# A new order of the steps in the repeated block of an attention kernel

## The chip, the cores and the metric

The kernel runs on one core of one Trainium2 chip. The metric is the device time of one execution in microseconds. Before the change the median of three runs is 2043.42 us (2042.2 to 2047.28).

## What is computed

Four layers follow one another on an input of 4 x 1024 tokens of width 128: attention, a gated feed-forward layer, a state-space layer and another feed-forward layer, each with a residual and a layer norm. Only the attention is touched by the change:

```python
b, n, _ = x.shape            # 4, 1024, 128
h, dk, dv = (16, 64, 64)
q = (x @ Wq + bq).reshape(b, n, h, dk).transpose(0, 2, 1, 3)
k = (x @ Wk + bk).reshape(b, n, h, dk).transpose(0, 2, 1, 3)
v = (x @ Wv + bv).reshape(b, n, h, dv).transpose(0, 2, 1, 3)
scores = jnp.einsum('bhqd,bhkd->bhqk', q / jnp.sqrt(jnp.float32(dk)), k)
allowed = half_causal_allowed(n)   # rows of the first half see the first half, others are causal
attn = jax.nn.softmax(jnp.where(allowed, scores, -jnp.inf), axis=-1)
out = jnp.einsum('bhqk,bhkd->bhqd', attn, v)
out = out.transpose(0, 2, 1, 3).reshape(b, n, h * dv)
return out @ Wo
```

## The kernel before

The attention is worked off in 32 repeats, one for each batch and pair of heads. In each repeat c = 0 stands for the first 512 queries and c = 1 for the second 512; j counts blocks of 128 keys. All engines run through the same list of steps, each doing its own part of a step, so that the list sets the order of the work on every engine. The list of the repeated block is written out by hand as `PAIR` and read into `MID`. `START` and `END` frame the 32 repeats; the first repeat uses `FIRST` (MID without the steps that belong to the repeat before), the last one `LAST`, a list of its own. The other 30 use MID, most of them two to a pass of a hardware loop.

The steps are these. A number -1 ahead means that the step belongs to the repeat before.

- `unit n` (n = 0 to 3): the keys (n even) or queries (n odd) of one half of the tokens for the next repeat. TensorE makes three matmuls of 512 columns (lines 487 to 489) into the bank `pj`, ScalarE rounds and stores the high part (line 414), VectorE the low part (line 637), which frees the bank.
- `values h`: eight matmuls of 128 columns (line 496) into `pj`, read by VectorE (line 643).
- `max c n`: two matmuls of queries and keys (line 525), with a mask behind them if c = 1 and n is odd (line 504, four small matmuls); VectorE takes the maximum (line 651). `fold` (line 656) joins the partial maxima, once in a repeat.
- `turn c`: a transpose of the maxima on TensorE into `pj` (line 538), which VectorE writes out as `mx` (line 665).
- `score c j`: eight matmuls in four pairs, one for each of two heads (lines 550, 552, 554, 556), with a mask if c = 1 and j is 4 or more. ScalarE takes the exponentials of both heads (line 433) and GpSimd adds them up (line 364).
- `pv c j`: the weighting of the values with the exponentials (line 571) into the bank `po`; `drain` copies it out on ScalarE (line 447).
- `sum c`: the sums of the exponentials over the keys (line 583) into `pj`. ScalarE takes logarithm and exponential for the reciprocal (lines 439, 441), then `invert` refines it on VectorE (lines 671, 675), which frees `pj`. `scale` multiplies on GpSimd (line 372), and SP sends the result out.
- `split`: GpSimd splits the weights of a later repeat into high and low parts (lines 336 to 344).

Three places are shared. The bank `pj` takes units, values, turns and sums in the order of the list, each waiting for the semaphore `pj_free` of the one before. Scores and maxima take turns in a ring of three pairs of banks (`RING = 3`, `ring_free`). The exponentials go round four slots (`ESLOTS = 4`); the exponentials of a score wait until the weighting four places back is done. Order of the waits and slots is worked out from the list by `turn`, `ring_slot` and `ring_before`, so they follow when the list changes.

On TensorE, the matmuls of scores, maxima and masks have 64 rows and 128 columns of the array (the profile writes 64\*128), those of units, values and turns 128\*128, those of weightings and sums 128\*64.

Of the kernel before, what the change touches and what calls it, by code (L numbers as in the profile page):

```python
# [63 lines left out]
def attention_and_gated(nc, xT, wpk, ident, masks, pick, ot_d, following, x_tok, scales, s3, y_d):  # L64
# [26 lines left out]


    PAIR = """
        score 0 0, unit 0, max 1 6, max 1 7, score 0 1, pv -1 6, fold, pv -1 7, drain -1, unit 1, score 0 2, pv 0 0, turn 1
        score 0 3, score 1 0, sum -1, pv 0 1, pv 0 2, pv 0 3, invert -1, max 0 0, drain 0, score 1 1, unit 2, scale -1
        score 1 2, max 0 1, score 1 3, unit 3, pv 1 0, pv 1 1, values 0, max 0 2, max 1 0, split, max 0 3, pv 1 2, sum 0
        pv 1 3, invert 0, max 1 1, score 1 4, score 1 5, scale 0, turn 0, pv 1 4, pv 1 5, max 1 2, max 1 3, score 1 6
        values 1, score 1 7, max 1 4, max 1 5
    """

    def read(text):
# [2033 lines left out]
def program(nc, x_tok, xT, wpk, masks, pick, wo, w_in, w_hid, w_out, scales, s3, w_proj, taps, conv, w_x, w_dt, a_log,  # L2135
            w_mix, sel, w1, w2, b1, b2, ident, out):

    ot_d = nc.dram_tensor("attended", [CHUNKS, P, PAIRS, BANK], F32, kind="Internal").ap()
    y_d = nc.dram_tensor("after_gated", [CHUNKS, P, TILES, P], F32, kind="Internal").ap()
    z_d = nc.dram_tensor("after_mixer", [CHUNKS, P, TILES, P], F32, kind="Internal").ap()  # L2140
    with ExitStack() as ctx:
        given = GatedInputs(nc, ctx, ot_d, x_tok, wo, w_in, w_hid, w_out)
        attention_and_gated(nc, xT, wpk, ident, masks, pick, ot_d, given, x_tok, scales, s3, y_d)
    mixer_and_ternary(nc, y_d, w_proj, taps, conv, w_x, w_dt, a_log, w_mix, sel, ident, z_d, w1, w2, b1, b2, out)
# [79 lines left out]
```

## Time and profile before

| what | value |
|---|---|
| median of three runs | 2043.42 us |
| the profiled execution | 2043.29 us |
| its span | 2041.5 us |
| TensorE, matmuls | 1885.0 us, 92% of the span |
| VectorE | 1365.9 us, 67% |
| GpSimd | 1279.1 us, 63% |
| ScalarE | 937.6 us, 46% |

The span goes from the first to the last instruction of the profiled execution. The repeats of the attention run from about 28 us to about 1100 us. Times of single instructions count from the start of the span. PE is TensorE, PEld its weight loads, DVE VectorE, ACT ScalarE, POOL GpSimd. A matmul's end is modelled and matmuls overlap, so their starts say more than their lengths: the time of a step on TensorE is taken here from its first start to the first start of the next step.

### The profile page before, as it was taken

What the parts mean: (1) busy time and instruction counts of PE and PEld (TensorE: products, weight loads), DVE (VectorE), ACT (ScalarE), POOL (GpSimd) and SP (SyncE); (2) the same over time, 40 slices, a digit from 0 to 9 for tenths busy, and PEclk for the clock granted to TensorE, in tenths of its full rate; (3) what the DMA queues carried; (4) which work ended last, traced back from release to release, by engine and by line L of the source; (5) the groups of instructions that cost most, each with busy time, mean ns of one, the idle gap of its engine ahead of it and who ended that gap; (6) DMA issues with size and microseconds to landing.
All of it is one profiled execution on the core that took longest, in us unless ns stands there. A gap on an engine that the chain in (4) does not pass through costs nothing. (4 is left out here: it accounts for less than half of the span.)

```text
span 2041.5 us, 31785 instructions
## 1 busy us (share of the span) xinstructions
PE 1885.0 (92%) x10738; PEld 1112.7 (55%) x10738; DVE 1365.9 (67%) x1706; ACT 937.6 (46%) x1145; POOL 1279.1 (63%) x830
## 2 busy tenths in 40 slices
PE   7999999999999999999997999999479898888787
PEld 4555555555555555555554788787344453534346
DVE  5656566666666666666564344444389999999998
ACT  3455545545454545454544222332365646455334
POOL 5677777777777776767675222222056877768664
PEclk9999999999999999999999999999779999999899
DMA  2301010101010101010110212110334443344431
GB/s 97 121 32 47 31 46 31 46 31 46 31 46 31 46 31 46 31 46 31 46 63 16 93 57 98 51 51 10 100 115 147 143 156 135 134 142 166 146 103 62
DMA packets 49143, 148.20 MB, mean 73 GB/s; under 512 B 6274, under 2 KB 7042, under 8 KB 47684
## 3 DMA queue, kind: packets, MB, share of 16 engines
q1 hardware_dynamic: 49092, 147.55, 20.8%
q8 instruction: 28, 0.46, 0.1%
q14 instruction: 23, 0.19, 0.0%
HBM read 124.20 MB, written 23.33 MB: 72 GB/s over the span
## 5 line engine op out<-in xcount | busy, mean ns | idle before, releaser
L364 POOL TENSOR_TENSOR a_acc<-a_acc,a_e 128x1024 f32<-128x1024 f32 (+3 forms) x256 | 502.0, 1961 | 89.3 <-ACT a_e L433 77.9
L433 ACT ACTIVATE a_e<-a_bank 128x1024 f32<-128x1024 f32 (+3 forms) x384 | 345.8, 918 | 335.2 <-PE a_bank L556 180.3
L1644 POOL TENSOR_TENSOR m_hc<-m_hs,m_cs 128x1024 f32<-128x1024 f32 x128 | 302.1, 2370 | 155.2 <-DVE m_hs L2033 108.9
L571 PE MATMUL a_bank<-a_e,a_v 128*64 128x512 f32 (+3 forms) x1536 | 334.6, 549 | 0.4 <-ACT a_e L433 0.2
L2033 DVE TENSOR_TENSOR_SCAN m_hs<-m_pa,m_pb 128x1024 f32<-128x1024 f32 x128 | 292.4, 2285 | 8.2 <-issue 2.4
L651 DVE TENSOR_REDUCE a_part<-a_bank 128x2 f32<-128x1024 f32 (+3 forms) x256 | 252.2, 1017 | 55.0 <-PE a_bank L525 54.9
L364 POOL TENSOR_TENSOR a_acc<-a_e 128x1024 f32<-128x1024 f32 x64 | 153.2, 2394 | 208.7 <-ACT a_e L433 208.7
L1893 PE MATMUL m_py<-m_hc,m_idf 128*128 128x512 f32 x512 | 245.7, 604 | 0.0
L1676 ACT ACTIVATE m_pa<-m_dt,m_av 128x1024 f32<-128x1024 f32 x128 | 144.4, 1145 | 145.1 <-DVE m_hs L2033 144.6
L571 PEld LDWEIGHTS a_bank<-a_e,a_v 128*64 128x64 f32 x1536 | 95.8, 136 | 166.6 <-issue 110.3
L833 POOL TENSOR_SCALAR f_ah<-f_act 128x512 fp32r<-128x512 f32 x96 | 68.3, 711 | 160.5 <-ACT f_act L905 138.2
L550 PE MATMUL a_bank<-a_qh,a_kh 64*128 64x512 f32 (+3 forms) x768 | 168.7, 435 | 0.1
L651 DVE TENSOR_REDUCE a_nmc<-a_bank 128x2 f32<-128x1024 f32 x128 | 155.9, 1219 | 13.1 <-PE a_bank L525 13.0
L1881 PE MATMUL m_pb<-m_xs,m_sl 128*128 128x512 f32 x256 | 98.8, 468 | 67.5 <-DVE m_hs L2033 67.0
L2026 DVE TENSOR_TENSOR m_pb<-m_pb,m_dtx 128x1024 f32<-128x1024 f32 x128 | 154.6, 1208 | 4.0 <-PE m_pb L1881 3.8
L1086 DVE TENSOR_TENSOR f_al<-f_act,f_ah 128x512 fp32r<-128x512 f32 x96 | 68.0, 708 | 127.0 <-POOL f_ah L833 127.0
L1893 PEld LDWEIGHTS m_py<-m_hc,m_idf 128*128 128x128 f32 x512 | 99.8, 195 | 83.3 <-issue 71.9
L552 PE MATMUL a_bank<-a_ql,a_kh 64*128 64x512 f32 (+3 forms) x768 | 143.1, 368 | 0.0
L556 PE MATMUL a_bank<-a_mx,a_onr 64*128 64x512 f32 (+3 forms) x768 | 143.0, 368 | 0.0
L554 PE MATMUL a_bank<-a_qh,a_kl 64*128 64x512 f32 (+3 forms) x768 | 142.9, 368 | 0.0
L525 PE MATMUL a_bank<-a_kh,a_qh 64*128 64x512 f32 (+3 forms) x768 | 136.3, 418 | 1.5 <-ACT a_qh L414 0.8
L671 DVE TENSOR_TENSOR a_bank<-a_bank,a_inv 128x512 f32<-128x512 f32 x64 | 44.8, 700 | 124.8 <-ACT a_inv L441 124.8
(213 smaller groups left out, 3310.5 us busy)
## 6 DMA issues: line engine op xcount, KB each, us to landing
m_cs<-readout_rows SPq DMA_DIRECT2D x128, 512.0 KB, 3.7
a_xb<-in_xT SPq DMA_DIRECT2D x32, 512.0 KB, 4.1
attended<-a_ots SPq DMA_DIRECT2D x64, 256.0 KB, 2.0
f_ot<-attended SPq DMA_DIRECT2D x8, 2048.0 KB, 7.8
a_w<-in_wpk SPq DMA_DIRECT2D x32, 257.0 KB, 2.7
a_e<-in_xT SPq DMA_DIRECT2D x4, 512.0 KB, 8.0
f_xt<-in_x_tok SPq DMA_DIRECT2D x8, 256.0 KB, 7.6
f_raw<-in_w_hid SPq DMA_DIRECT2D x2, 1024.0 KB, 8.8
```

The source lines that it names most:

```text
L364: pool.tensor_tensor(acc[:, c, :, lo:BANK], before[:, :, lo:BANK], e[:, slot, :, lo:BANK], ALU.add).then_inc(add_done, 1)
L433: act.activation(e[:, slot, :, lo:BANK], ps[:, at, :, lo:BANK], ACT.Exp).then_inc(s_free, 1)
L550: pe.matmul(ps[:, at, h, lo:BANK], kh[rows, slot, keys], qh[rows, slot, queries], start=True, stop=False)
L552: pe.matmul(ps[:, at, h, lo:BANK], kh[rows, slot, keys], ql[rows, slot, queries], start=False, stop=False)
L556: m = pe.matmul(ps[:, at, h, lo:BANK], onr[rows, :], mx[rows, queries], start=False, stop=not diag)
L571: m = pe.matmul(po[h * DK:(h + 1) * DK, lo:BANK], v[:, slot, j, h * DK:(h + 1) * DK], e[:, exp_no(0, c, j) % ESLOTS, h, lo:BANK], start=(j ...
L651: dve.tensor_reduce(dst, pm[:, :, 0:width], AX.X, ALU.max, negate=True).then_inc(mx_free, 1)
L1644: pool.tensor_tensor(hc[:, s % HC, :], hs[:, s % HS, :], cs[:, s % CS, :], ALU.mult).then_inc(hc_done, 1)
L1676: act.activation(pa[:, s % PA, :], dt[:, b % 2, c, :], ACT.Exp, scale=av[:, c * NS + n:c * NS + n + 1]).then_inc(a_done, 1)
L1893: m = pe.matmul(py[:, half_of(half)], idf[:, :], hc[:, s % HC, half_of(half)], start=False, stop=(n == NS - 1))
L2026: dve.tensor_tensor(pb[:, s % PB, :], pb[:, s % PB, :], dtx[:, b % 2, c, :], ALU.mult).then_inc(px_done, 1)
L2033: dve.tensor_tensor_scan(hs[:, s % HS, :], pa[:, s % PA, :], pb[:, s % PB, :], 0.0, ALU.mult, ALU.add).then_inc(scan_done, 1)
```

## The change

The list `PAIR` is written in another order. The steps in it are the same 46 steps of TensorE, the same eight of the other engines; nothing else in the kernel changes. MID and FIRST follow from it; START, LAST and END stay.

```diff
     PAIR = """
-        score 0 0, unit 0, max 1 6, max 1 7, score 0 1, pv -1 6, fold, pv -1 7, drain -1, unit 1, score 0 2, pv 0 0, turn 1
-        score 0 3, score 1 0, sum -1, pv 0 1, pv 0 2, pv 0 3, invert -1, max 0 0, drain 0, score 1 1, unit 2, scale -1
-        score 1 2, max 0 1, score 1 3, unit 3, pv 1 0, pv 1 1, values 0, max 0 2, max 1 0, split, max 0 3, pv 1 2, sum 0
-        pv 1 3, invert 0, max 1 1, score 1 4, score 1 5, scale 0, turn 0, pv 1 4, pv 1 5, max 1 2, max 1 3, score 1 6
-        values 1, score 1 7, max 1 4, max 1 5
+        unit 0, pv -1 6, pv -1 7, drain -1, max 1 6, max 1 7, score 0 0, unit 1, score 0 1, score 0 2, score 0 3
+        max 0 0, fold, unit 2, pv 0 0, pv 0 1, turn 1, pv 0 2, pv 0 3, sum -1, max 0 1, invert -1, score 1 0
+        score 1 1, score 1 2, max 0 2, unit 3, max 0 3, drain 0, score 1 3, score 1 4, values 0, pv 1 0, sum 0
+        max 1 0, scale -1, split, max 1 4, invert 0, score 1 5, pv 1 1, pv 1 2, score 1 6, max 1 3, max 1 2, turn 0
+        pv 1 3, pv 1 4, pv 1 5, values 1, max 1 5, max 1 1, scale 0, score 1 7
     """
```

`pv -1 6` and `pv -1 7` are the last two weightings of the repeat before, `sum -1` its second sum.

## Rows read from the trace of the kernel before

**Rows 1.** Windows view, 600 to 700 us: busy us (count) by engine, clock, DMA share, GB/s:

```profile
600.00:700.00 100.00, 100.00 (x710) 54.22 (x712) 62.19 (x75) 50.29 (x66) 72.42 (x49) 1.00 0.12 39
```

**Rows 2.** Instructions of line 656, 95 to 1000 us: durations ns, first and last start:

```profile
L656 DVE TENSOR_REDUCE a_nmc<-a_part x27: 172/174/176, 101.2 to 974.0; 128x8 f32<-128x16 f32 x27
```

**Rows 3.** Timeline of TensorE: start us, us busy, line, operation, count:

```profile
605.08 0.39 PE L556 MATMUL a_bank<-a_mx,a_onr 64*128 64x512 f32 x2
605.39 1.08 PE L571 MATMUL a_bank<-a_e,a_v 128*64 128x512 f32 x4
606.40 0.33 PE L538 MATMUL a_bank<-a_idf,a_nmc 128*128 128x128 f32 x1
606.66 0.50 PE L550 MATMUL a_bank<-a_qh,a_kh 64*128 64x512 f32 x2
607.00 0.40 PE L552 MATMUL a_bank<-a_ql,a_kh 64*128 64x512 f32 x2
...
607.46 0.39 PE L556 MATMUL a_bank<-a_mx,a_onr 64*128 64x512 f32 x2
607.70 0.40 PE L550 MATMUL a_bank<-a_qh,a_kh 64*128 64x512 f32 x2
```

**Rows 4.** Timeline of TensorE's weight loads at the same place:

```profile
606.66 0.19 PEld L550 LDWEIGHTS a_bank<-a_qh,a_kh 64*128 64x128 f32 x2
606.77 0.19 PEld L552 LDWEIGHTS a_bank<-a_ql,a_kh 64*128 64x128 f32 x2
```

**Rows 5.** Timeline of TensorE around masks (line 504):

```profile
625.57 0.29 PE L504 MATMUL a_bank<-a_mkb 64*128 64x128 bf16 x4
625.67 0.42 PE L550 MATMUL a_bank<-a_qh,a_kh 64*128 64x384 f32 x2
625.93 0.34 PE L552 MATMUL a_bank<-a_ql,a_kh 64*128 64x384 f32 x2
...
626.46 0.29 PE L504 MATMUL a_bank<-a_mkb 64*128 64x128 bf16 x4
626.68 0.33 PE L538 MATMUL a_bank<-a_idf,a_nmc 128*128 128x128 f32 x1
```

**Rows 6.** Timeline of all engines at two ends of a repeat:

```profile
631.89 0.38 ACT L433 ACTIVATE a_e<-a_bank 128x256 f32<-128x256 f32 x1 [1.21 <-PE a_bank L504]
632.14 0.29 PE L504 MATMUL a_bank<-a_mkb 64*128 64x128 bf16 x4
632.41 0.50 PE L550 MATMUL a_bank<-a_qh,a_kh 64*128 64x512 f32 x2
...
665.75 0.29 PE L504 MATMUL a_bank<-a_mkb 64*128 64x128 bf16 x4
665.93 0.50 PE L550 MATMUL a_bank<-a_qh,a_kh 64*128 64x512 f32 x2
```

**Rows 7.** Timeline of all engines, values 1 of a repeat: matmuls and reader:

```profile
629.97 1.16 PE L496 MATMUL a_bank<-a_w,a_xb 128*128 128x128 f32 x8
631.16 0.69 DVE L643 TENSOR_TENSOR a_v<-a_bank,a_w 128x512 f32<-128x512 f32 x1 [0.16 <-PE a_bank L496]
```

**Rows 8.** Timeline of all engines, unit 1: first matmul and last reader:

```profile
603.38 0.50 PE L487 MATMUL a_bank<-a_xh,a_wh 128*128 x1
605.10 0.75 DVE L637 SCALAR_TENSOR_TENSOR a_ql<-a_bank,a_w,a_qh 128x512 fp32r<-128x512 f32 x1 [0.21 <-ACT a_qh L414]
```

**Rows 9.** Timeline of all engines, sum 0: matmuls and last reader:

```profile
622.48 1.03 PE L583 MATMUL a_bank<-a_acc,a_ones 128*64 128x512 f32 x4
625.58 0.69 DVE L675 SCALAR_TENSOR_TENSOR a_rs<-a_bank,a_inv 128x512 f32<-128x512 f32 x1
```

**Rows 10.** Timeline of all engines: exponentials of score 0 2:

```profile
605.51 1.02 ACT L433 ACTIVATE a_e<-a_bank 128x1024 f32<-128x1024 f32 x1 [0.44 <-PE a_bank L556]
```

**Rows 11.** Page, costliest groups: busy us, mean ns, idle before:

```profile
L651 DVE TENSOR_REDUCE a_nmc<-a_bank 128x2 f32<-128x1024 f32 x128 | 155.9, 1219 | 13.1 <-PE a_bank L525 13.0
```

**Rows 12.** Waits view, 129 to 1035 us: total us, times, longest us:

```profile
PEld a_bank L525 <- issue: 38.0, 54, 0.8
```

## Prediction

> **What bounds the kernel now.** I read the windows first, then TensorE in order of time, then the waits. In the attention part TensorE is busy for the whole of a 100 us window at full clock, while VectorE, ScalarE and GpSimd have 38, 50 and 28 us to spare [rows 1]. So the order of TensorE's steps sets the time, and the other engines only matter where a step waits for them. One repeat (one batch and pair of heads) takes (974.0 - 101.2) / 26 = 33.57 us [rows 2]. MID, the list that changes, runs 30 times and FIRST, derived from it, once.
>
> A busy TensorE still has seams. Three shapes of matmul follow each other: scores and maxima use 64 rows x 128 columns (call them A), units, values and turns 128 x 128 (B), weightings and sums 128 x 64 (C). Inside a run of one shape a pair of 512-column matmuls starts every 0.24 us (607.46 to 607.70). Before another shape the pair takes 0.31 us (605.08 to 605.39), and the first pair after it 0.34 us (606.66 to 607.00) [rows 3]. A change of shape thus costs about 0.08 + 0.10, say 0.2 us. The loads show why: at 606.66 the load starts with its own matmul, while the next group's load (606.77) starts 0.23 us ahead of its matmul at 607.00 [rows 3, 4]. A mask (line 504) costs 0.10 us when a score follows and 0.22 us when another shape follows; the pair after a mask takes 0.26 us though it has only 384 columns [rows 5].
>
> **What the change does, part by part.**
>
> No instruction is added or removed in MID, so each step keeps its price and only neighbours and waits count.
>
> *Fewer changes of shape.* Going round the old list once, the shape changes 23 times; round the new one 21 times (both have six runs of weightings and sums; the runs of projections or turns between others fall from 17 openings of A or B to 15). Two fewer at 0.2 us: -0.40 us a repeat.
>
> *Masks.* Of eight masks, six were followed by their own shape and two by another; now it is five and three. One slow pair after a mask goes, worth about 0.1, and one mask becomes dearer beyond the change of shape by 0.02 to 0.05: -0.04 us, counted from rows 5.
>
> *The end of a repeat.* Score 0 0 reuses the bank that score 1 7's exponentials read. They end at 631.89 + 0.38 = 632.27, and score 0 0 starts at 632.41, 0.27 us after a mask that elsewhere costs 0.10; at the other end it is 0.18 [rows 5, 6]. Mean excess (0.17 + 0.08) / 2 = 0.13. In the new order unit 0, two weightings and two maxima (2.4 us) stand between the two scores, so this wait goes: -0.13 us. It also gives 632.41 - 632.27 = 0.14 us as the time from a release to a matmul, used below.
>
> Together -0.57; adding the 46 steps one by one in their new neighbourhood gives 33.01 us, which is -0.56. I take -0.56.
>
> *What becomes late.* I placed the new steps on TensorE by running sums and checked each wait. One bank serves all units, values, sums and turns. Unit to unit or turn: the bank is free 605.10 + 0.75 - 603.38 = 2.47 us after the unit starts [rows 8]. Unit 2 to turn 1 is now 0.89 + 0.91 + 0.96 = 2.76 us; with 0.14 for the release the slack is 0.15. Unit 0 to unit 1 has 3.46, unit 1 to unit 2 4.1. Sum to next user: 625.58 + 0.69 - 622.48 = 3.79 us [rows 9]. Sum -1 to unit 3 is 4.40 us, but max 0 1 now stands ahead of invert -1 on VectorE, and its reduction (1.22 us [rows 11], ready 0.2 us after its matmuls) holds VectorE 0.3 us past the point where invert could begin: slack 0.2. Sum 0 to turn 0 has 5.7.
> Values to next user: 631.16 + 0.69 - 629.97 = 1.88 us [rows 7]. Values 0 to sum 0 is now values 1.09 + pv 1 0 0.91 = 2.00 us (before, maxima, a weighting and more lay between). With 0.14 for the release, sum 0 is ready 0.02 us late and its load is no longer ahead: 0.1 us, bounds 0 and 0.3.
> Exponentials have four slots; scores and maxima share three pairs of banks. The exponentials of score 1 4 reuse the slot that pv 1 0 reads, and pv 1 0 now comes after score 1 4. So they start at the end of pv 1 0 (1.08 us [rows 3]), plus 0.1 to 0.2 for the release, and take 1.02 [rows 10]; score 1 5 needs their bank 2.34 to 2.44 us after pv 1 0 starts and its place is at 0.91 + 0.96 + 0.34 + 0.23 = 2.44. On top of sum 0's delay that costs 0 to 0.2; I take 0.07. Three exponentials after score 1 0 (0.93 apart at best against 0.92 for a score) leave score 1 3 about 0.1 of slack, at no cost.
> At the loop's edge unit 0 comes right after the branch with its counters; no row shows this, the nearest are the ends above (0.27 with the wait in it). I take 0.03, bounds 0 and 0.81, the longest idle time of the loads that nothing but issue explains [rows 12].
> GpSimd gets its second sums, scale and split later; it has 28% spare [rows 1]. Its last add now ends some 1.8 us into the next repeat, while the slot is wanted at 7.4. Split ends about 3.4 us before unit 0 wants the weights. SP's queue waits later in send, as scale 0 moves to the repeat's end; its next load follows some 3 us into the repeat and is used by split 24 us later, so nothing is paid.
>
> Sum: -0.56 + 0.10 + 0.07 + 0.03 = -0.36 us a repeat, times 31 = -11.2 us. The seams to START and LAST, which stay as they are: 0, plus or minus 1. Against the profiled execution (2043.29 us; its span 2041.5), which lies 0.1 us under the median of 2043.42: 2043.3 - 11.2 = 2032.
>
> **The skill against the rows.** The Trainium skill, TensorEngine Tiling (Array Packing), Key Properties, says that changing the tiling mode drains TensorE. In the rows the weighting at 605.39 starts 0.08 us before the score's last pair ends (605.08 + 0.39) [rows 3], so not all of it is drained. With a full drain a change would cost 0.39 - 0.24 + 0.10 = 0.25 instead of 0.2 and the sum would be 3 us lower, 2029.
>
> **Rivals.**
> 1. *All new waits are hidden.* Then the whole -0.56 stays: 31 x 0.56 = 17.4, 2026. For it: all the slacks above are within 0.1 us of zero. Against: two of them are used at once.
> 2. *The new waits cost more*: sum 0 and score 1 5 together 0.25 to 0.5 (their upper bounds) instead of 0.17. Then -0.28 to -0.03 a repeat, 2035 to 2042. For it: turn 1 and score 1 3, which I put at nothing, have only 0.15 and 0.1 of slack.
> 3. *Changes of shape are free*: then only the end of the repeat gains, 31 x 0.13 = 4, and the waits cost 31 x 0.2 = 6: 2045. The mechanism: loads run ahead of running matmuls whatever the shape. The row with the load at 606.66 speaks against it [rows 4].
> The Trainium skill, TensorE: Matmul & The Clock Gate, Step-by-step, says that weight loads are pulled ahead of running matmuls when row groups don't conflict or the background buffer is free; taken without exception it would give this rival, and the rows at each change of shape contradict it.
> 4. *Slower: the head of the repeat.* Unit 0 follows score 1 7 and two short maxima, whose 128-column groups give TensorE's sequencer little lead, and needs counters, three waits and an address from the loop register first. If it starts 0.81 us late in each repeat [rows 12], 31 x 0.81 = 25 less 12.1 (the sum without the 0.03): 13 us slower, 2056. It decides from 12.1 / 31 = 0.39 us a repeat. Against: the two ends seen lose only 0.18 and 0.27 in all [rows 6].
>
> **How the numbers follow.** Forecast (2028 to 2035): 0.64. Rival 1: 0.10. Rival 2: 0.15. Rival 3: 0.04. Rival 4: 0.07. A measurement of this kernel tells about 0.3%, 6.1 us, from no change: faster means below 2037.3. That is the forecast, rival 1 and half of rival 2, 0.81; same, the rest of rival 2 and rival 3, 0.12; slower, rival 4, 0.07. The range takes the forecast, rival 1 and most of rival 2: 2026 to 2040.
>
> **What would show it.** The instructions of line 656 should be 33.2 us apart. The first pair after a mask at score 0 0 should no longer wait. Sum 0 (line 583) should start 2.1 us after values 0 (line 496), score 1 5 about 2.5 to 2.6 after pv 1 0, turn 1 2.76 after unit 2. Unit 0 should start 0.69 us after score 1 7. I am wrong if the spacing of the repeats stays at 33.5 (changes of shape are free, or the bank of the projections takes all back), and then the waits of lines 583, 550 and 487 for VectorE and ScalarE tell which.

## The result and the profile after

The changed kernel takes 2027.8 us (median of four runs, 2027.13 to 2028.49) against 2045.35 us of the kernel before measured beside it (2042.2 to 2048.14). The ratio is 0.9913 with a 95% interval of 0.9901 to 0.9925, 17.6 us less. The forecast was 2032 with a range of 2026 to 2040 and 11.2 us less: right in direction and inside the range, more than a third short in size. It lies 0.2 us below the 2028 to 2035 that had been given 0.64.

The head of the page and its row of TensorE; then the windows view of the same 100 us as in [rows 1] (busy us and count of TensorE, its loads, VectorE, ScalarE, GpSimd, then clock, DMA share, GB/s); then the instructions of line 656, one a repeat, which answer to [rows 2]:

```profile
span 2025.5 us, 31813 instructions
PE 1871.9 (92%) x10738; PEld 1128.4 (56%) x10738; DVE 1361.1 (67%) x1706; ACT 936.4 (46%) x1145; POOL 1278.6 (63%) x830
```

```profile
600.00:700.00 100.00, 100.00 (x722) 55.99 (x720) 62.44 (x76) 50.09 (x66) 74.11 (x50) 1.00 0.12 39
```

```profile
L656 DVE TENSOR_REDUCE a_nmc<-a_part x28: 164/165/167, 103.5 to 992.7; 128x8 f32<-128x16 f32 x28
```

TensorE is still busy all of the time and the others still have slack; what changed is how far apart the repeats are: (992.7 - 103.5) / 27 = 32.93 us, 0.64 less than the 33.57 of [rows 2]. Thirty repeats of MID make 19.1 us of it. The profiled span fell by only 16.0 us. What lies outside the 30 repeats (span less 30 spacings) took 2041.5 - 1007.1 = 1034.4 us before and 2025.5 - 987.9 = 1037.6 after. The run of the same kernel further down shows that this part varies without the change.

The place of sum 0 in the timeline (start us, us busy, engine, line, operation, tiles, count), which I had marked as late:

```profile
641.60 1.16 PE L496 MATMUL a_bank<-a_w,a_xb 128*128 128x128 f32 x8
642.68 1.08 PE L571 MATMUL a_bank<-a_e,a_v 128*64 128x512 f32 x4
642.79 0.69 DVE L643 TENSOR_TENSOR a_v<-a_bank,a_w 128x512 f32<-128x512 f32 x1 [0.88 <-PE a_bank L496]
643.61 1.08 PE L583 MATMUL a_bank<-a_acc,a_ones 128*64 128x512 f32 x4
643.96 1.02 ACT L433 ACTIVATE a_e<-a_bank 128x1024 f32<-128x1024 f32 x1 [2.27 <-PE a_bank L571]
644.62 0.73 PE L525 MATMUL a_bank<-a_kh,a_qh 64*128 64x512 f32 x4
645.19 0.34 PE L550 MATMUL a_bank<-a_qh,a_kh 64*128 64x384 f32 x2
```

The eight matmuls of values 0 are read by VectorE until 642.79 + 0.69 = 643.48. Sum 0 starts at 643.61, 2.01 us after values 0 and 0.13 us after that reading, and takes 1.01 us until the next step; in a run of its shape with its load ahead it would start at 643.59 and take 0.96. Together 0.07 us are lost here. The exponentials of score 1 4 start at 643.96, 1.28 us after pv 1 0 (its 1.08 and 0.20 for the release), and end at 644.98. Score 1 5 starts at 645.19, right where the two maxima ahead of it leave off (644.62 + 0.34 + 0.23); it loses nothing.

Two ends of a repeat, which answer to [rows 6]:

```profile
621.39 0.29 PE L504 MATMUL a_bank<-a_mkb 64*128 64x128 bf16 x4
621.61 0.50 PE L487 MATMUL a_bank<-a_xh,a_wh 128*128 x1
...
654.33 0.29 PE L504 MATMUL a_bank<-a_mkb 64*128 64x128 bf16 x4
654.55 0.50 PE L487 MATMUL a_bank<-a_xh,a_wh 128*128 x1
654.66 0.39 ACT L433 ACTIVATE a_e<-a_bank 128x256 f32<-128x256 f32 x1 [5.17 <-PE a_bank L504]
655.45 0.76 PE L571 MATMUL a_bank<-a_e,a_v 128*64 128x256 f32 x6
```

Score 1 7's mask is followed by unit 0 after 0.22 us at both ends, the price of a mask at a change of shape [rows 5], whether the loop branches there or not. The exponentials of score 1 7 end at 654.66 + 0.39 = 655.05, and the weighting that follows unit 0 is due at 655.45. Nothing waits for them any more.

### The profile page after: what moved, and what is told of

It is laid out like the page before. It is cut to its first block and busy times, and to the rows that moved or that the text cites. A ratio compares the mean times of both kernels' runs of the same rounds, so it can differ in the third digit from the quotient of the medians.

```text
span 2025.5 us, 31813 instructions
## 1 busy us (share of the span) xinstructions
PE 1871.9 (92%) x10738; PEld 1128.4 (56%) x10738; DVE 1361.1 (67%) x1706; ACT 936.4 (46%) x1145; POOL 1278.6 (63%) x830
## 5 line engine op out<-in xcount | busy, mean ns | idle before, releaser
L433 ACT ACTIVATE a_e<-a_bank 128x1024 f32<-128x1024 f32 (+3 forms) x384 | 339.4, 919 | 362.8 <-PE a_bank L504 181.1
L525 PE MATMUL a_bank<-a_kh,a_qh 64*128 64x512 f32 (+3 forms) x768 | 153.3, 434 | 1.1 <-ACT a_qh L414 0.8
L550 PE MATMUL a_bank<-a_qh,a_kh 64*128 64x512 f32 (+3 forms) x768 | 153.1, 396 | 0.9 <-ACT a_e L433 0.6
L905 ACT ACTIVATE f_act<-a_bank,f_sc 128x512 f32<-128x512 f32 x64 | 44.2, 691 | 174.7 <-PE a_bank L954 149.3
```

The lines of the kernel that those rows point to most:

```text
L433: act.activation(e[:, slot, :, lo:BANK], ps[:, at, :, lo:BANK], ACT.Exp).then_inc(s_free, 1)
L525: m = pe.matmul(pm[:, h, 0:width], qh[rows, slot, c * BANK + t * P:c * BANK + (t + 1) * P], kh[rows, slot, k * BANK:k * BANK + width], sta ...
L550: pe.matmul(ps[:, at, h, lo:BANK], kh[rows, slot, keys], qh[rows, slot, queries], start=True, stop=False)
```

## The experiments

All experiments are orders of the same 46 steps of TensorE. For each, the spacing of line 656 tells more than the time, since it doesn't contain what varies outside the repeats. The span of the profiled execution stands with each time; the fence right below it is the row of line 656 (count, first and last start). The first two runs change the kernel before, the others the changed kernel. Step times that stand without a row are means over the repeats between 95 and 1000 us of the trace, from a step's first start to that of the next step.

**One step of the kernel before moved: does the end of the repeat alone give its share?**

```diff
-        score 0 0, unit 0, max 1 6, max 1 7, score 0 1, pv -1 6, fold, ...
+        unit 0, max 1 6, max 1 7, score 0 0, score 0 1, pv -1 6, fold, ...
```

> The kernel before with one step moved: score 0 0 stands behind max 1 7 instead of ahead of unit 0. The shape still changes 23 times in a repeat; only the wait of score 0 0 for the exponentials of score 1 7 at the end of a repeat loses its ground. Theory (that wait cost 0.13 us a repeat): the spacing of line 656 falls from 33.57 to 33.44 us and the time by 31 x 0.13 = 4 us, to 0.998 of before. Rival (the whole gain comes from fewer changes of shape): spacing 33.57, time unchanged.

Measured: 2080.43 us (four runs), ratio 1.0171 (1.0148 to 1.0194); span 2077.4 us.

```profile
L656 DVE TENSOR_REDUCE a_nmc<-a_part x26: 172/174/176, 102.2 to 968.6; 128x8 f32<-128x16 f32 x26
```

The spacing is (968.6 - 102.2) / 25 = 34.66 us, 1.09 more than before. Both theories missed. The timeline of one repeat shows a wait that neither had:

```profile
618.09 0.73 PE L525 MATMUL a_bank<-a_kh,a_qh 64*128 64x512 f32 x4
619.15 0.50 PE L550 MATMUL a_bank<-a_qh,a_kh 64*128 64x512 f32 x2 [0.20 <-DVE a_part L651]
619.67 2.35 DVE L651 TENSOR_REDUCE a_part<-a_bank 128x2 f32<-128x1024 f32 x2
620.94 0.50 PE L550 MATMUL a_bank<-a_qh,a_kh 64*128 64x512 f32 x2 [0.60 <-DVE a_part L651]
```

Four maxima, max 1 4 to max 1 7, now follow each other in the ring of three pairs of banks. Two maxima with a mask behind the second take 0.67 us in the kernel before; here the first row (max 1 6 and max 1 7, begun at 618.09) is followed by score 0 0 only at 619.15, because its bank holds max 1 5's result and VectorE reaches it late; score 0 1 starts at 620.94, 1.79 us after score 0 0 instead of 1.02 (a score behind a mask, followed by its own shape), when the first of the two reductions that begin at 619.67 is over (2.35 / 2 = 1.18 us). So score 0 0 ahead of unit 0 was no accident: it gave VectorE a microsecond to empty the ring. The changed order gets that time from unit 0 and the two weightings ahead of max 1 6. The experiment says nothing on the wait it was made for. Nor could it have shown a gain: the mask of max 1 5 now stands ahead of unit 0, another shape, and takes 0.22 us, about as much as the 0.27 and 0.18 that mask and wait took together [rows 6].

**The same question asked without a run of maxima.**

```diff
-        ... pv 1 4, pv 1 5, max 1 2, max 1 3, score 1 6
-        values 1, score 1 7, max 1 4, max 1 5
+        ... pv 1 4, pv 1 5, max 1 3, max 1 2, score 1 6
+        score 1 7, values 1, max 1 4, max 1 5
```

> The kernel before with score 1 7 ahead of values 1 (and max 1 3 ahead of max 1 2, so that the bank of score 1 7 is free in time): still 23 changes of shape and as many masks at the end of a run, but the exponentials of score 1 7 end 1.1 us sooner before the next repeat's score 0 0. This isolates the wait at the end of a repeat, which the run with score 0 0 behind the maxima replaced by another one. Theory (that wait costs 0.13 us a repeat): spacing of line 656 33.57 - 0.13 = 33.44 us, time 4 us lower, 0.998 of before. Rival (the excess at the end of a repeat belongs to the loop's branch and counters, not to the exponentials): spacing 33.5 to 33.57, and alternating repeats keep different lengths.

Measured: 2044.13 us (ten runs), ratio 0.9994 (0.9984 to 1.0004), a difference that can't be told from none; span 2042.6 us.

```profile
L656 DVE TENSOR_REDUCE a_nmc<-a_part x27: 172/175/176, 102.0 to 974.1; 128x8 f32<-128x16 f32 x27
```

The spacing is (974.1 - 102.0) / 26 = 33.54, only 0.03 below [rows 2]: the theory's 33.44 is missed, and by the spacing alone the rival (the loop's branch) would stand. TensorE in order of time, at the mask of score 1 6 and at the end of the repeat, with VectorE's reductions of max 1 3 and max 1 2 ahead of them:

```profile
629.61 1.82 DVE L651 TENSOR_REDUCE a_part<-a_bank 128x2 f32<-128x512 f32 x2 [1.45 <-PE a_bank L504]
630.16 0.30 PE L504 MATMUL a_bank<-a_mkb 64*128 64x128 bf16 x4
630.35 0.33 PE L550 MATMUL a_bank<-a_qh,a_kh 64*128 64x128 f32 x2
...
632.68 0.29 PE L504 MATMUL a_bank<-a_mkb 64*128 64x128 bf16 x4
632.77 0.48 PE L550 MATMUL a_bank<-a_qh,a_kh 64*128 64x512 f32 x2
```

Score 0 0 (632.77) now starts 0.09 us after the mask, and 0.10 at the next end of a repeat (666.23 to 666.33), against 0.27 and 0.18 in [rows 6]. The wait at the end of a repeat is gone at both kinds of end: max 1 5 and score 0 0 together take 0.15 us less. The branch had a part in it: in the kernel before, repeats that end with the branch are 33.61 us long and the others 33.52. Here, with the same branch, the lengths no longer alternate (33.52 to 33.56), as they would by the rival. So the branch adds 0.09 where score 0 0 waits for the exponentials, and nothing where it doesn't.

The rest of the run gave 0.11 of it back, in a wait of its own. Score 1 7 takes over the bank of max 1 3 and starts 0.19 us after the mask of score 1 6, 0.05 us after VectorE's first reduction is over, in every repeat; where the same step follows a mask without such a wait, in the changed kernel, it starts after 0.10 us. So the term is confirmed at its place, at 0.15 for 0.13, and the total of this run alone would have hidden it.

**Four changes of shape put back into the changed kernel.**

```diff
-        max 0 0, fold, unit 2, pv 0 0, pv 0 1, turn 1, pv 0 2, pv 0 3, sum -1, max 0 1, invert -1, score 1 0
+        fold, unit 2, pv 0 0, max 0 0, pv 0 1, turn 1, pv 0 2, max 0 1, pv 0 3, sum -1, invert -1, score 1 0
```

> The changed kernel with max 0 0 moved between pv 0 0 and pv 0 1, and max 0 1 between pv 0 2 and pv 0 3: 25 changes of shape instead of 21, and no new late wait. Theory (0.2 us for a change of shape): the spacing of line 656 rises from 32.93 by 4 x 0.2 = 0.8 to 33.73 us, the time by 31 x 0.8 = 25 us against the changed kernel, 2053, 1.004 of before. Rival (changes of shape cost nothing and the gain is all in the waits): spacing 32.93, time as the changed kernel, 0.991 of before.

Measured: 2048.33 us (ten runs), ratio 1.0018 (1.0007 to 1.0028); span 2043.2 us.

```profile
L656 DVE TENSOR_REDUCE a_nmc<-a_part x27: 164/165/166, 100.8 to 975.3; 128x8 f32<-128x16 f32 x27
```

The spacing is (975.3 - 100.8) / 26 = 33.63, 0.70 above the changed kernel. That is 0.175 for each of the four, where 0.2 was expected; the rival, at 32.93, is out. The split is in TensorE's timeline:

```profile
607.62 1.08 PE L571 MATMUL a_bank<-a_e,a_v 128*64 128x512 f32 x4
608.63 0.51 PE L525 MATMUL a_bank<-a_kh,a_qh 64*128 64x512 f32 x2
609.07 1.08 PE L571 MATMUL a_bank<-a_e,a_v 128*64 128x512 f32 x4
610.08 0.33 PE L538 MATMUL a_bank<-a_idf,a_nmc 128*128 128x128 f32 x1
```

The lone maximum lasts 609.07 - 608.63 = 0.44 us, with entry and leaving on it, where one of several in a run takes 0.23: +0.21. The weighting in front of it lasts 1.01 us, with both its ends exposed; in the changed kernel's timeline a weighting takes 0.86 us inside a run, 0.91 as the first and 0.96 as the last. Opening a run of weightings thus costs 0.05 and leaving it 0.10, while opening a run of the other two shapes costs 0.11. The four changes make two more runs of scores and maxima and two more of weightings: 2 x (0.11 + 0.10) + 2 x (0.05 + 0.10) = 0.72, which the 0.70 measured bears out. The change under test saves two runs of scores and maxima and none of weightings.

**The wait for the bank of the projections made longer.**

```diff
-        ... score 1 3, score 1 4, values 0, pv 1 0, sum 0
+        ... score 1 3, score 1 4, values 0, sum 0, pv 1 0
```

> The changed kernel with sum 0 ahead of pv 1 0, right behind values 0; 21 changes of shape as before that. Theory (the bank pj is free 1.88 us after values 0 starts and a matmul 0.14 us after that, as in the working of the prediction): sum 0 starts 2.02 us after values 0 instead of 1.09, 0.93 us of idle TensorE, less the 0.07 that sum 0 loses in the changed kernel: spacing 32.93 + 0.86 = 33.8 us, time 27 us above the changed kernel, 2055, 1.005 of before. Rival (other work on the bank or the sequencer sets it, the wait is not the place's): spacing within 0.2 of 32.93.

Measured: 2078.36 us (four runs), ratio 1.0165 (1.0143 to 1.0186); span 2074.6 us.

```profile
L656 DVE TENSOR_REDUCE a_nmc<-a_part x26: 163/164/166, 103.9 to 970.6; 128x8 f32<-128x16 f32 x26
```

The spacing is (970.6 - 103.9) / 25 = 34.67, 1.74 above the changed kernel where 0.86 was expected. All engines in order of time:

```profile
635.12 1.16 PE L496 MATMUL a_bank<-a_w,a_xb 128*128 128x128 f32 x8
636.31 0.69 DVE L643 TENSOR_TENSOR a_v<-a_bank,a_w 128x512 f32<-128x512 f32 x1 [0.88 <-PE a_bank L496]
637.13 1.08 PE L583 MATMUL a_bank<-a_acc,a_ones 128*64 128x512 f32 x4 [0.86 <-DVE a_v L643]
638.04 1.03 PE L571 MATMUL a_bank<-a_e,a_v 128*64 128x512 f32 x4
639.26 1.02 ACT L433 ACTIVATE a_e<-a_bank 128x1024 f32<-128x1024 f32 x1 [4.05 <-POOL a_acc L364]
640.34 0.44 PE L550 MATMUL a_bank<-a_qh,a_kh 64*128 64x384 f32 x2 [0.61 <-ACT a_e L433]
```

Sum 0 starts at 637.13, 2.01 us after values 0 at 635.12: the expected 2.02, and the profile names VectorE's reading of the values as what ended 0.86 us of idle time. The surplus is a second wait further on. (The profile names GpSimd as what released the exponentials at 639.26, as one of its adds ends there. By the code they need the add of score 1 1, long done, and pv 1 0, which ends at 638.04 + 1.03 = 639.07.) Weighting pv 1 0 starts 0.9 us later than in the changed kernel, the exponentials of score 1 4 wait for it, and score 1 5 starts at 640.34, 2.30 us after pv 1 0. That is the chain which the prediction had put at 2.34 to 2.44 us. In the changed kernel there are 2.44 us of other steps in it and it costs nothing; here sum 0 is no longer among them. The steps left in it, pv 1 0 and two maxima, take 1.53 us, so the same chain sticks out by 0.77, and score 1 5, whose load no longer runs ahead, takes 1.02 us instead of 0.92. The waits add up: 0.86 + 0.77 + 0.10 = 1.73. The expectation had the first of them right and left the second out.

**A further order, with 19 changes of shape.**

```diff
         score 1 1, ... values 0, pv 1 0, sum 0
-        max 1 0, scale -1, split, max 1 4, invert 0, score 1 5, pv 1 1, pv 1 2, score 1 6, max 1 3, max 1 2, turn 0
-        pv 1 3, pv 1 4, pv 1 5, values 1, max 1 5, max 1 1, scale 0, score 1 7
+        pv 1 1, pv 1 2, scale -1, split, score 1 5, invert 0, max 1 0, score 1 6, max 1 4, turn 0, pv 1 3, pv 1 4
+        pv 1 5, values 1, max 1 3, max 1 1, max 1 2, scale 0, score 1 7, max 1 5
```

> A further order of the same steps: the four weightings and the sum between values 0 and turn 0 stand in one run, the scores and two maxima in another, and max 1 2 and max 1 3 move behind values 1: 19 changes of shape instead of 21. Theory (0.2 us for a change, waits by the places of the ring): -0.40 us, and max 1 4 waits 0.1 to 0.25 us for the exponentials of score 1 5: spacing 32.65 to 32.8 us, time 2019 to 2023, 0.987 to 0.989 of before. Rival (the ring of three banks is full with so many scores and maxima in a row, and the maxima's 1.22 us on VectorE come to the path): spacing over 33.1, 2033 or more.

Measured: 2045.76 us (ten runs), ratio 1.0001 (0.9991 to 1.0012); span 2045.1 us.

```profile
L656 DVE TENSOR_REDUCE a_nmc<-a_part x27: 162/163/166, 103.6 to 975.7; 128x8 f32<-128x16 f32 x27
```

The spacing is (975.7 - 103.6) / 26 = 33.54. The rival was right: two changes fewer, and 0.6 us a repeat lost.

```profile
629.03 0.69 DVE L643 TENSOR_TENSOR a_v<-a_bank,a_w 128x512 f32<-128x512 f32 x1 [2.02 <-PE a_bank L496]
629.48 0.48 PE L525 MATMUL a_bank<-a_kh,a_qh 64*128 64x512 f32 x2
629.63 3.01 DVE L651 TENSOR_REDUCE a_part<-a_bank 128x2 f32<-128x512 f32 x4
630.37 0.33 PE L550 MATMUL a_bank<-a_qh,a_kh 64*128 64x128 f32 x2 [0.40 <-DVE a_part L651]
```

Score 1 7 starts at 630.37, 0.89 us after max 1 2 began. It takes over the bank of max 1 3, and that reduction begins at 629.63, behind the reading of values 1 (629.03) in VectorE's queue. The place names a remedy, score 1 7 first:

```diff
-        pv 1 5, values 1, max 1 3, max 1 1, max 1 2, scale 0, score 1 7, max 1 5
+        pv 1 5, values 1, score 1 7, max 1 3, max 1 1, max 1 2, scale 0, max 1 5
```

> The order with 19 changes, with score 1 7 right behind values 1 and max 1 3, max 1 1, max 1 2, max 1 5 behind it. In the first version of it score 1 7 started 0.57 us late, as it needed the bank of max 1 3, whose reduction stood on VectorE behind the reading of values 1. Theory: that wait goes, the two around max 1 4 (0.3 us) stay, max 1 5 may wait 0 to 0.2 for the reduction of max 1 3: spacing 33.54 - 0.57 = 32.97, bounds 32.8 and 33.1, level with the changed kernel's 32.93, time 2026 to 2033. Rival (the ring and VectorE are full at this place whatever the order): spacing stays above 33.3.

Measured: 2040.58 us (nine runs), ratio 0.9976 (0.9966 to 0.9986); span 2039.4 us.

```profile
L656 DVE TENSOR_REDUCE a_nmc<-a_part x27: 161/163/167, 104.5 to 975.5; 128x8 f32<-128x16 f32 x27
```

The spacing is (975.5 - 104.5) / 26 = 33.50: out of the bounds of the theory and above the rival's 33.3. Score 1 7's wait is gone, but the time came back in the same place: max 1 2 starts 0.12 us late, for the bank of score 1 7's exponentials, and max 1 5 some 0.3 us late, for the bank of max 1 3, whose reduction still stands behind the reading of values 1. The rest came at the loop's edge. TensorE at an end of a repeat with the loop's branch, and at one without:

```profile
631.28 0.28 PE L504 MATMUL a_bank<-a_mkb 64*128 64x128 bf16 x4
631.78 0.50 PE L487 MATMUL a_bank<-a_xh,a_wh 128*128 x1 [0.21 <-issue]
...
664.93 0.29 PE L504 MATMUL a_bank<-a_mkb 64*128 64x128 bf16 x4
665.15 0.50 PE L487 MATMUL a_bank<-a_xh,a_wh 128*128 x1
```

```profile
PE a_bank L487 <- issue: 2.3, 13, 0.2
```

Unit 0 starts 0.50 us after the last mask where the loop branches (0.45 to 0.50 in all passes) and 0.22 us where it doesn't, every second repeat, and the waits view (total us, times, longest) has 13 idle times before line 487 that end with nothing but issue. This is the mechanism of rival 4, at 0.23 to 0.28 us for a branch. In the changed kernel, with the same branch and the same first step, both ends cost 0.22. What differs is that the short maxima at the end now wait for banks, max 1 2 and then max 1 5, the last step ahead of the branch. In the first version with 19 changes, where the last wait ends 1.1 us ahead of the branch, both kinds of end cost 0.21 to 0.25. A likely cause is that TensorE's queue has run empty when the branch comes; no run here tests that by itself. Neither version beats the changed kernel.

**The changed kernel once more.**

> The changed kernel once more, on the same chip as the other two runs: spacing 32.93 us, time 0.991 of before. The part of the time outside the repeats should differ from its first profile by up to 4 us, as it did among the kernels so far, which would show that the 3 us lost after the last repeat in the first profile aren't the change's.

Measured: 2024.87 us (2023.5 to 2029.3, four runs), ratio 0.9897 (0.9881 to 0.9914).

```profile
span 2027.5 us, 31813 instructions
L656 DVE TENSOR_REDUCE a_nmc<-a_part x28: 161/164/165, 103.2 to 992.4; 128x8 f32<-128x16 f32 x28
```

The spacing is (992.4 - 103.2) / 27 = 32.93 again. Outside the repeats lie 2027.5 - 987.9 = 1039.6 us, 2 more than in its first profile. The same sum gives 1034.2 to 1038.8 for the six other orders, 1034.4 for the kernel before, and the executions of the kernel before alone range from 2041.71 to 2049.78 us. So some 5 us of this part come and go with the execution, and the 3 us by which the first profile fell short of 19 are of that size. In the traces they lie behind the 30 repeats (972.6 us before, 975.4 and 977.7 in the two profiles of the changed kernel); what sets them I haven't traced. For the same reason the gain is 17.6 us by the first comparison and 21.4 by this one (2046.22 to 2024.87), on both sides of the 19.1 that the repeats give.

## Why the prediction was right, and where it was short

Both traces hold the same 10738 matmuls, so each of the 46 steps can be timed before and after. The differences, in us a repeat, add up to the measured 0.64 and the forecasts to 0.36, but for 0.01 of rounding:

| term | forecast | measured |
|---|---|---|
| changes of shape | -0.40 | -0.30 |
| masks and the steps behind them | -0.04 | -0.20 |
| the wait at the end of a repeat | -0.13 | -0.15 |
| pairs inside runs | 0 | -0.07 |
| new waits | +0.20 | +0.09 |

The mechanism was right: TensorE's order set the time, and the waits were found at the places named. The sizes were right only in part, and two of the misses, of 0.10 and 0.16, went against each other.

**Changes of shape.** Counted right (23 to 21). For a run of scores or maxima that opens with a wide step the price was right as well: 0.11 + 0.10 in the run with four more, against the 0.2 to which 0.08 + 0.10 had been rounded up. But two of the nine such runs in the old order open with a step of 128 columns (score 1 7 and max 1 1), and none of the seven in the new one does. The first two pairs of score 1 7, in the kernel before behind values 1, and in the changed one behind a mask:

```profile
631.06 0.33 PE L550 MATMUL a_bank<-a_qh,a_kh 64*128 64x128 f32 x2
631.22 0.28 PE L552 MATMUL a_bank<-a_ql,a_kh 64*128 64x128 f32 x2
```

```profile
653.75 0.28 PE L504 MATMUL a_bank<-a_mkb 64*128 64x128 bf16 x4
653.85 0.30 PE L550 MATMUL a_bank<-a_qh,a_kh 64*128 64x128 f32 x2
653.99 0.28 PE L552 MATMUL a_bank<-a_ql,a_kh 64*128 64x128 f32 x2
```

A pair inside this step takes 0.11 us, so opening a run with it costs 0.16 - 0.11 = 0.05, where a wide step costs 0.11. All openings together fell from 0.85 to 0.74 us, and two leavings of 0.10 went: 0.30, not 0.40.

**Masks: the term that was mis-sized.** "-0.04 us, counted from rows 5" turned out as 0.20. One slow pair behind a mask went, as foreseen. But two others are now pairs of 128 columns (max 1 1 and score 1 7), and for these a mask ahead costs 0.14 - 0.11 = 0.03 us instead of 0.08: 0.18 for the three. Turn 0 has lost its mask as a neighbour and takes 0.26 us instead of 0.31, and one mask dearer beyond the change of shape took 0.03 back. The list of 33.01 us has the same fault as far as can be seen, a price carried along from a place with other neighbours: the changed kernel's spacing without its new waits is 32.84, 0.17 under the list. The prediction doesn't show the list's entries, so which of them were off stays open.

**The end of a repeat.** 0.13 forecast, 0.15 measured, both in the changed kernel and in the run with score 1 7 ahead of values 1. The forecast put all of it down to the exponentials; at every second end 0.09 of it came with the branch.

**Pairs inside runs.** Nothing was forecast. In the longer runs of scores a pair starts 0.23 us after the last one or slightly less, 0.07 us in all; no run shows why.

**The new waits.** Forecast 0.20 a repeat, measured 0.09. Sum 0: 0.07 for 0.10, with its start 2.01 us after values 0 as worked out. There is luck in that: the 0.14 for a release was read behind ScalarE's exponentials where the loop branches. At the other ends score 0 0 starts 0.05 us after them, and score 1 5 does in the run with sum 0 moved, while the start of sum 0 behind VectorE's reading happens to take 0.13. Score 1 5: nothing for 0.07; the chain is 2.30 us, just under my 2.34 to 2.44, against 2.44 of other steps. Unit 0 at the head of the repeat: 0.02 for 0.03. Turn 1, unit 3 and score 1 3, put at nothing with slacks of 0.1 to 0.2, cost nothing.

**The sum.** -0.64 a repeat instead of -0.36. The 0.28 between them are 0.17 from the steps (the first four rows of the table; 33.01 us in the list, 32.84 measured) and 0.11 from the waits. The time, 2027.8, is between the forecast and the first rival ("all new waits are hidden", 2026), and nearer to the rival, but not by its mechanism: half of the waits stayed. Rival 3 (changes of shape are free) is refuted by the run with four more. Rival 4 doesn't happen in the changed kernel, but in an order close to it.

On the drain that the Trainium skill's TensorEngine Tiling (Array Packing) page speaks of, under Key Properties: a change costs 0.15 or 0.21 us in the run with four more, 0.70 for the four. Four full drains at the 0.25 of the prediction's estimate would make 1.0, so the trace doesn't show a full drain.

## What to carry to other kernels

When one engine is busy all the time, its order still has a price: count how often the shape of its matmuls changes, price an opening and a leaving from two rows each, narrow steps apart from wide ones, and take a step's cost only from a place with the same neighbours on both sides. Then check every shared place (bank, slot, ring) by its chain, start to release, against the steps that now stand between. Here the chain of 1.88 + 0.14 us gave the start of sum 0 to 0.01 us in two orders, and the chain behind the exponentials, worked out at 2.34 to 2.44, took 2.30 where something waited for it; but in that order it had been left out of the sum. Two waits in one repeat add up if the second step's chain starts behind the first wait, and a step that looks movable may be what gives another engine time to empty the ring. At the end, add up the step times of both traces: a total that is nearly right can hide terms that are off in opposite directions.

## What was not expected of the hardware

- Four maxima with nothing but a unit between them cost more than two changes of shape save: the ring is emptied by VectorE at 1.18 us each, while TensorE makes one in 0.23 to 0.33 us (+1.09 us a repeat). Three in a row, as in the kernel before, cost nothing extra: 0.34, 0.23 and 0.33 us.
- Steps of 128 columns lose less at a seam: 0.05 us instead of 0.11 when they open a run, 0.03 instead of 0.08 behind a mask.
- From a release to the start of the matmul that waited it took 0.05 us at some places and 0.13 at others. At sum 0, with the sum right behind the values, it was 0.13 in the 28 repeats inside the loop and 0.05 in the two outside it; why isn't shown.
- The branch of the hardware loop costs TensorE nothing visible in the changed kernel (0.22 us at both kinds of end), 0.09 us in the kernel before, where the first step behind it waits, and 0.23 to 0.28 us in an order in which the last step ahead of it waits.
